# Cross-attention on Trainium2: value products of two key tiles together, three banks for scores and two for row maxima

## The chip, the cores and the metric

The kernel runs on one core of one Trainium2 chip. The metric is the time of one execution on the device, in microseconds (us). The profile is one execution taken by the hardware profiler; all times within it are counted from the start of its span. Engines are named as in the profile: PE is TensorE (PEld its weight loads), DVE is VectorE, ACT is ScalarE, POOL is GpSimd, SP is SyncE.

## What is computed

One decoder layer: self-attention with 32 heads, cross-attention with 16 heads, and a mixture of 64 experts plus a shared one, with a layer norm behind each. The change touches the cross-attention, 4 batches of 256 queries against 1601 keys of a context: the first 257 keys are of one kind ("image"), the other 1344 of another ("text", cut at a length per batch). Each kind has its own softmax, and the two results are added:

```python
def attention(q, k, v, kv_mask=None):
    s = jnp.einsum('bqhd,bkhd->bhqk', q, k) * SCALE
    if kv_mask is not None:
        s = jnp.where(kv_mask[:, None, None, :], s, jnp.float32(-1000000000.0))
    p = jax.nn.softmax(s, axis=-1)
    return jnp.einsum('bhqk,bkhd->bqhd', p, v)
...
img_x = attention(q, k_img, v_img)
txt_x = attention(q, k, v, kv_mask)
out = (txt_x + img_x).reshape(b, -1, DIM)
return out @ w_o.T + b_o
```

A softmax needs the maximum of each row of scores. The kernel computes the products of queries and keys twice: once with the queries on the partitions, to take the row maxima, and once with the keys on the partitions and the maxima already subtracted, for the exponentials.

## The kernel before

The cross-attention runs through 16 **quarters**: 4 batches `b` times 4 groups `g` of 4 heads. A quarter goes through 13 key tiles of 128 keys (the last has 65) in 13 **tile steps** `t`. For each key tile PE makes the *scores* of two pairs of heads (`scores`, two matmuls and one PSUM bank a pair, `score[0]` and `score[1]`), ACT turns each pair into exponentials in SBUF (`exponentials`, a ring of 6 pairs, `probs`), and PE multiplies these with the values (`weigh_values`: for each of 4 heads a float32 matmul with a 128x32 weight, the four side by side in four strips of 32 columns of the array, accumulated in the bank `outs` over all tiles). Key tile 2 holds the boundary between the two kinds of keys and needs two such blocks.

Meanwhile the maxima of the *next* quarter are taken: 32 *products for the maxima* (`max_chunk`: 8 of 257 columns, then 24 of 448), each in one PSUM bank of a ring of `RING = 3` (`wide[0]` to `wide[2]`), and each reduced by DVE (`maximum`), which frees the bank. The first `LEAD = 3` of them are issued at tile step 11 of the quarter ahead, and the other 29 at tile steps 0 to 9 (`chunks_at`: two at step 0, three at each of the others). At step 10 DVE puts the maxima together (`write_maxima`), at step 11 PE turns them into place (`turn_maxima`), and DVE copies the turned queries (`copy_queries`), with which the next quarter's scores begin; in DVE's queue the reduces of the three leading products stand behind that copy.

Between these, at the end of a tile step, PE does *preparation* for the next batch, in `prepare`, at steps fixed by tables (`KEY_STEP`, `FILL_STEP` and so on, counted from 0 to 51 over the four quarters of a batch): projections of keys, turning of key tiles, projection of queries, and in the fourth quarter one projection of values a step (`project_values`). All of them use the bank `work`, that is `wide[3]`. The last batch has no next one, so its quarters have no such preparation. At fixed steps PE also turns the outputs of the quarter before (`turn_outputs`, step 3) and, in a batch's first quarter, finishes the batch before (`turn_attn`, `project_out`, `turn_x2`).

Each engine runs its own instruction stream in order, as written in the kernel, and waits on semaphores: a score pair waits for the exponentials that last used its bank, a product for the maxima for the reduce that last used its bank, a value product for its tile's exponentials. The experts follow the last quarter; some of their work is already in it (`last_quarter`). `turn_comb` in it turns the router's weights into a free bank (`turned_bank`).

## Time and profile before

| | |
|---|---|
| time, median of 3 runs | 1224.93 us (1224.44 to 1225.16) |
| profiled execution, its own time | 1223.97 us |
| its span in the trace | 1222.2 us |
| cross-attention's 16 quarters in the trace | 447.9 to 930.0 us |
| PE busy, share of the span | 1133.4 us, 93% |
| DVE busy | 842.6 us, 69% |
| ACT busy | 572.1 us, 47% |
| POOL busy | 523.4 us, 43% |
| granted TensorE clock, mean | 0.982 |

Busy time is the union of an engine's instructions; a busy PE is not PE at its peak, since matmuls overlap and their ends are modelled. So the distance from the start of one group of matmuls to the start of the next says more than their durations do.

### The profile page before, as it was taken

The page shows a single profiled execution, that of the slowest core. Times are in us where ns is not written, and L with a number is a line of the kernel's source. Part 1 is how long each engine was busy: PE and PEld are TensorE (multiplying, and loading weights), DVE is VectorE, ACT ScalarE, POOL GpSimd, SP SyncE. Part 2 cuts the span into 40 slices and gives each one's busy share as a digit, 9 for nine tenths or more (in the row PEclk, how much of TensorE's full clock was granted, in tenths as well). Part 3 has the DMA queues.
Part 4 walks back from the last instruction along what each step waited for, and adds up shares of the span by engine and source line. Part 5 has one row for each costly group of instructions (what it writes and reads, how often), then busy time and mean ns, then how long its engine had stood idle before and what let it go on. Part 6 is the DMA issues. An engine that isn't in the chain of part 4 may idle for free.

```text
span 1222.2 us, 20622 instructions
## 1 busy us (share of the span) xinstructions
PE 1133.4 (93%) x7220; PEld 709.9 (58%) x7220; DVE 842.6 (69%) x1619; ACT 572.1 (47%) x1472; POOL 523.4 (43%) x695
## 2 busy tenths in 40 slices
PE   5999999999988679999999999999999999999996
PEld 2555555555556425545554655455445788888885
DVE  4866866866855567765877577756767767767766
ACT  1641641641732425565556555655666333333331
POOL 4754754654644516640566046710001334334343
PEclk9999999999998869999999999999999999999999
DMA  9000000000102493257113831282103333333311
GB/s 354 11 10 1 10 9 1 9 10 1 50 1 46 114 152 62 58 86 115 40 48 67 112 64 40 62 105 42 42 14 97 120 121 112 99 120 111 101 63 44
DMA packets 57362, 83.21 MB, mean 68 GB/s; under 512 B 9416, under 2 KB 34954, under 8 KB 57140
## 3 DMA queue, kind: packets, MB, share of 16 engines
q1 hardware_dynamic: 32564, 62.39, 23.6%
q10 hardware_dynamic: 24704, 19.60, 5.0%
q8 instruction: 55, 0.90, 0.3%
q14 instruction: 39, 0.32, 0.1%
HBM read 70.70 MB, written 11.27 MB: 67 GB/s over the span
## 4 chain that ended last, share of the span: by engine, by line
PE 53%; DVE 8%; ACT 3%; issue 2%; DMA 2%; POOL 0%; SPq 0%; ACTq 0%; POOLq 0%; DVEq 0%
PE outs L1697 8%; PE wide L846 8%; PE wide L1555 7%; PE xscore L1675 6%; PE wide L1641 6%; PE wide L872 4%; DVE mx_part L1937 4%; PE outs L846 4%; PE xturn L846 3%; PE xscore L872 3%; ACT probs L2302 2%; DMA key_parts<-k_parts 1%; DVE k_rest L1910 1%; PE xturn L1659 1%; PE xturn L1714 1%
## 5 line engine op out<-in xcount | busy, mean ns | idle before, releaser
L2302 ACT ACTIVATE probs<-xscore 128x512 f32<-128x512 f32 (+1 forms) x416 | 225.2, 596 | 119.1 <-PE xscore L1675 112.7
L1937 DVE TENSOR_REDUCE mx_part<-wide 128x1 f32<-128x448 f32 x384 | 214.3, 616 | 55.0 <-PE wide L1641 54.7
L1113 POOL TENSOR_TENSOR act_w<-prod,mix_w 128x512 f32<-128x512 f32 x66 | 107.0, 1622 | 183.7 <-DVE prod L1017 183.7
L1675 PE MATMUL xscore<-qTx,kTx 128*128 128x256 bf16 (+1 forms) x832 | 132.9, 276 | 12.1 <-ACT probs L2302 9.0
L1697 PE MATMUL outs<-probs,v 128*32 128x256 f32 (+2 forms) x1792 | 142.4, 392 | 0.1
L1641 PE MATMUL wide<-kTx,qT 128*128 128x448 bf16 (+1 forms) x512 | 126.8, 345 | 16.4 <-DMA kTx<-key_parts 11.0
L598 ACT ACTIVATE probs<-score,negm 128x128 f32<-128x128 f32 (+1 forms) x256 | 104.1, 419 | 60.8 <-DVE negm L391 52.5
L542 POOL TENSOR_TENSOR probs<-probs,rden 128x256 f32<-128x256 f32 (+1 forms) x128 | 103.7, 840 | 59.4 <-DVE rden L407 59.4
L513 POOL TENSOR_TENSOR y_sin<-hT,sin 128x256 f32<-128x256 f32 x80 | 93.6, 1189 | 75.0 <-DVE hT L434 74.1
L1675 PEld LDWEIGHTS xscore<-qTx,kTx 128*128 128x128 bf16 (+1 forms) x832 | 71.5, 99 | 72.8 <-ACT probs L2302 49.0
L1555 PE MATMUL wide<-w_kv,ctxT 128*128 128x256 f32 (+1 forms) x360 | 98.3, 398 | 8.6 <-issue 5.8
L846 PE MATMUL wide<-h_parts,w_parts 128*128 128x512 f32 x420 | 103.6, 394 | 0.4 <-DVE gated L1009 0.4
L414 DVE COPY probsT<-turn 128x768 f32<-128x768 f32 x64 | 60.2, 941 | 48.4 <-PE turn L276 48.4
L846 PEld LDWEIGHTS wide<-h_parts,w_parts 128*128 128x128 f32 x420 | 78.4, 188 | 19.1 <-issue 1.2
L1555 PEld LDWEIGHTS wide<-w_kv,ctxT 128*128 128x128 f32 (+1 forms) x360 | 60.6, 186 | 36.4 <-issue 22.6
L1641 PEld LDWEIGHTS wide<-kTx,qT 128*128 128x128 bf16 x512 | 49.7, 99 | 50.7 <-DVE mx_part L1937 20.7
L1697 PEld LDWEIGHTS outs<-probs,v 128*32 128x32 f32 (+2 forms) x1792 | 35.2, 107 | 66.5 <-issue 45.2
L391 DVE TENSOR_REDUCE negm<-score 128x2 f32<-128x256 f32 (+1 forms) x128 | 64.9, 547 | 7.7 <-PE score L264 7.6
L1937 DVE TENSOR_REDUCE mx<-wide 128x1 f32<-128x257 f32 x128 | 46.5, 417 | 33.4 <-PE wide L1641 33.4
L1170 ACT ACTIVATE th<-wide 128x512 f32<-128x512 f32 x35 | 20.9, 598 | 100.6 <-PE wide L846 100.6
L1009 DVE SCALAR_TENSOR_TENSOR gated<-th,wide 128x512 f32<-128x512 f32 x35 | 24.1, 688 | 61.3 <-ACT th L1170 61.3
L936 DVE TENSOR_TENSOR w_parts<-weights,w_parts 128x768 fp32r<-128x768 f32 x33 | 62.0, 1878 | 0.2 <-ACT w_parts L1145 0.2
(211 smaller groups left out, 2029.3 us busy)
## 6 DMA issues: line engine op xcount, KB each, us to landing
mix_w<-mix_rows SPq DMA_DIRECT2D x66, 256.0 KB, 3.3
kTx<-key_parts SPq DMA_DIRECT2D x72, 200.1 KB
weights<-in_pairs SPq DMA_DIRECT2D x33, 384.0 KB, 3.0
key_parts<-k_parts ACTq DMA_DIRECT2D x24, 384.0 KB, 3.9
shared<-in_qkv_wT ACTq DMA_DIRECT2D x3, 1024.0 KB, 9.6
ctxT<-in_ctxT SPq DMA_DIRECT2D x3, 896.0 KB, 6.8
kTx<-key_parts SPq DMA_DIRECT2D x24, 104.1 KB, 3.6
kTx<-key_parts SPq DMA_DIRECT2D x24, 96.0 KB
```

The lines of the kernel that those rows point to most:

```text
L513: op = nc.gpsimd.tensor_tensor(y_sin[:, i % 3, :].rearrange("p (h d) -> p h d", d=DH)[:, :, lo:lo + DH // 2], y[:, i % 3, :].rearrange("p ...
L542: op = nc.gpsimd.tensor_tensor(p, p, rden[:, g % 3, q, two].unsqueeze(2).broadcast_to([P, HEADS_H, hi - lo]), ALU.mult)
L598: op = nc.scalar.activation(probs[:, h % PROB_SLOTS, side, lo:hi], score[:, h % 2, side, lo:hi], ACT.Exp, bias=negm[:, g % 3, q, m:m + 1], ...
L846: mm = nc.tensor.matmul(bank[:, :], self.w_parts[slot][:, w, lo:lo + P], self.h_parts[c][:, h, k, :], start=(k == 0 and i == 0), stop=(k = ...
L872: mm = self.nc.tensor.matmul(self.y_banks[c][d][:, :], self.w_parts[slot][:, w, lo:lo + P], self.act_parts[:, par, a, :], start=(first and ...
L1113: self.nc.gpsimd.tensor_tensor(self.act_w[:, par, :], self.prod[:, par, :], self.mix[c][:, slot, :], ALU.mult)\
L1555: mm = nc.tensor.matmul(out[0:n, 0:D], keys, w, start=(i == 0), stop=(i == len(parts) - 1))
L1641: nc.tensor.matmul(max_bank(b, g, i)[:, 0:cols], qT0[:, h, q * P:(q + 1) * P], kT[:, h, lo:lo + cols], start=True, stop=True).then_inc(wid ...
L1675: mm = nc.tensor.matmul(score[pair][0:n, e * T:(e + 1) * T], kT[:, g * GH + j, t * P:t * P + n], qT[:, g % 2, j, :], start=True, stop=True)
L1697: mm = nc.tensor.matmul(outs[32 * j:32 * j + V_COLS, side_, :], v1[0:rows, v_tile, g * GH + j, :], probs[0:rows, (slot + j // 2) % 6, j % ...
L1937: nc.vector.tensor_reduce(mx_part[:, q, e, c - 1:c] if c else mx[:, q, e, 0:1], max_bank(b, g, i)[:, 0:cols], AX_X, ALU.max).then_inc(mx_r ...
L2302: nc.scalar.activation(probs[0:n, m % 6, :, :].rearrange("p e t -> p (e t)"), score[pair][0:n, :], ACT.Exp).then_inc(exp_done, 1)
```

## The change

Within a quarter the order on PE becomes: scores of the first pair, one product for the maxima, scores of the second pair, one product. At an even tile step the remaining (third) product follows at once, and no value product. At an odd tile step the value products of this tile and of the one before follow, and then the third product. Step 12 has its value product alone. The scores take their banks in turn from three (`score[0]`, `score[1]`, `wide[2]`), so the ring of the maxima has two (`RING = 2`). The ring of exponentials grows from 6 pairs to 8, and ACT's wait for the value products moves one tile further back to match. The projections of values begin one step later, at step 40 instead of 39, with two at step 51; their copies on ACT move likewise. The router's turned weights go to other banks, with one wait more. `LEAD`, `SPAN` and DVE's code are as they were.

```diff
     def turned_bank(self, part, j):
-        return self.y_banks[1][1] if part else self.y_banks[0][j // 4]
+        return self.y_banks[1][1] if part else (self.gu_banks[0][1], self.y_banks[0][1])[j // 4]
...
     LEAD = 3
-    RING = 3
+    RING = 2
     SPAN = 10
...
+    PROB_RING = 8
...
+        score_ring = (score[0][:, :], score[1][:, :], wide[:, 2, :])
...
+        def score_bank(b, m):
+
+            return score_ring[(b * N_S + m) % len(score_ring)]
...
-                for pair in range(2):
+                for pair in pairs:
                     m = (g * K_TILES + t) * 2 + pair
-                    pe.wait_ge(exp_done, at(b, N_S, max(m - 1, -b * N_S)))
+                    pe.wait_ge(exp_done, at(b, N_S, max(m - 2, -b * N_S)))
...
-                if step >= (N_GROUPS - 1) * K_TILES:
-                    project_values(b, step - (N_GROUPS - 1) * K_TILES)
+                if step > (N_GROUPS - 1) * K_TILES:
+                    project_values(b, step - (N_GROUPS - 1) * K_TILES - 1)
+                if step + 1 == N_GROUPS * K_TILES:
+                    project_values(b, K_TILES - 1)
...
                 scores(b, g, 0)
                 for t in range(K_TILES):
-                    if t + 1 < K_TILES:
-                        scores(b, g, t + 1)
-                    for i in chunks_at(t):
-                        max_chunk(*following, i)
-                    weigh_values(b, g, t)
+                    maxima = list(chunks_at(t))
+                    early = maxima[0:2] if t + 1 < K_TILES else []
+                    for pair in range(2):
+                        if t + 1 < K_TILES:
+                            scores(b, g, t + 1, (pair,))
+                        for i in early[pair:pair + 1]:
+                            max_chunk(*following, i)
+                    if t % 2 == 0:
+                        for i in maxima[len(early):]:
+                            max_chunk(*following, i)
+                    if t % 2 or t + 1 == K_TILES:
+                        for u in range(t - t % 2, t + 1):
+                            weigh_values(b, g, u)
+                    if t % 2:
+                        for i in maxima[len(early):]:
+                            max_chunk(*following, i)
                     if t == T_OUT and (b or g):
                         turn_outputs(*before(b, g))
...
             def last_quarter(b, g):
...
-                    weigh_values(b, g, step)
+                    if step % 2 or step + 1 == K_TILES:
+                        for u in range(step - step % 2, step + 1):
+                            weigh_values(b, g, u)
...
                 experts.pe_gate(gate, 0, 0, (1,))
+                pe.wait_ge(experts.comb_copied, -(-experts.PARTS[0][1] // 4))
                 experts.pe_up(up, 0, 0, (0,))
...
                     if pair == 0:
-                        act.wait_ge(pv_done, at(b, N_PV, max(g * K_TILES + t - 2, -b * N_PV)))
+                        act.wait_ge(pv_done, at(b, N_PV, max(g * K_TILES + t - 3, -b * N_PV)))
...
                 copy_outputs(b, g)
                 if b + 1 < B and g + 1 == N_GROUPS:
+                    copy_values(b + 1, K_TILES - 2)
                     copy_values(b + 1, K_TILES - 1)
```

The rows below are PE's instruction order, in which L1675 (L1681 in the changed kernel) is a score matmul, L1641 (L1647) a product for the maxima, L1697 (L1703) a value product, L1555 (L1561) a projection of values, L1659 (L1665) the turn of the maxima, and L1621 (L1627) a turn of queries. First PE at tile steps 4 and 5 of a batch's fourth quarter, before:

```order
L1675 MATMUL xscore<-qTx,kTx 128x256 x4
L1641 MATMUL wide<-kTx,qT 128x448 x3
L1697 MATMUL outs<-probs,v 32x256 x4
L1555 MATMUL wide<-w_kv,ctxT 128x256 x2
L1675 MATMUL xscore<-qTx,kTx 128x256 x4
L1641 MATMUL wide<-kTx,qT 128x448 x3
L1697 MATMUL outs<-probs,v 32x256 x4
L1621 MATMUL xturn<-ident_bf,q_stack 128x128 x8
```

The same two steps in the changed kernel:

```order
L1681 MATMUL xscore<-qTx,kTx 128x256 x2
L1647 MATMUL wide<-kTx,qT 128x448
L1681 MATMUL wide<-qTx,kTx 128x256 x2
L1647 MATMUL wide<-kTx,qT 128x448 x2
L1561 MATMUL wide<-w_kv,ctxT 128x256 x2
L1681 MATMUL xscore<-qTx,kTx 128x256 x2
L1647 MATMUL wide<-kTx,qT 128x448
L1681 MATMUL xscore<-qTx,kTx 128x256 x2
L1647 MATMUL wide<-kTx,qT 128x448
L1703 MATMUL outs<-probs,v 32x256 x8
L1647 MATMUL wide<-kTx,qT 128x448
L1627 MATMUL xturn<-ident_bf,q_stack 128x128 x8
```

The first step's value products have moved into the second step, a score pair in `wide` is the third bank, and at the first step the second and the third product for the maxima stand next to each other ahead of the projection. Then PE at the end of a quarter without preparation (tile steps 10 to 12 and the first scores of the next quarter), before:

```order
L1675 MATMUL xscore<-qTx,kTx 128x256 x4
L1697 MATMUL outs<-probs,v 32x256 x4
L1675 MATMUL xscore<-qTx,kTx 65x256 x4
L1697 MATMUL outs<-probs,v 32x256 x4
L1659 MATMUL xturn<-ident_bf,q_stack 128x128 x8
L1641 MATMUL wide<-kTx,qT 128x257 x3
L1697 MATMUL outs<-probs,v 32x256 x4
L1675 MATMUL xscore<-qTx,kTx 128x256 x8
```

and in the changed kernel:

```order
L1681 MATMUL wide<-qTx,kTx 128x256 x2
L1681 MATMUL xscore<-qTx,kTx 128x256 x2
L1681 MATMUL xscore<-qTx,kTx 65x256 x2
L1681 MATMUL wide<-qTx,kTx 65x256 x2
L1703 MATMUL outs<-probs,v 32x256 x8
L1665 MATMUL xturn<-ident_bf,q_stack 128x128 x8
L1647 MATMUL wide<-kTx,qT 128x257 x3
L1703 MATMUL outs<-probs,v 32x256 x4
L1681 MATMUL xscore<-qTx,kTx 128x256 x4
```

The value products of tiles 10 and 11 have come together; the turn of the maxima and the three leading products behind it (L1641, L1647) stand as they stood, ahead of the last tile's value product and the next quarter's scores.

## Rows read from the trace of the kernel before

**Rows 1.** The page: share of the span by engine

```profile
PE 1133.4 (93%) x7220; PEld 709.9 (58%) x7220; DVE 842.6 (69%) x1619; ACT 572.1 (47%) x1472; POOL 523.4 (43%) x695
```

**Rows 2.** PE's waits in the 16 quarters: us, times, longest

```profile
PE xscore L1675 <- ACT probs L2302: 9.0, 16, 0.7
...
PE wide L1641 <- DVE mx_part L1937: 2.1, 11, 0.4
```

**Rows 3.** Timeline, fourth quarter, two steps: start, length, engine, count [idle before]

```profile
680.50 1.03 PE L1555 MATMUL wide<-w_kv,ctxT 128*128 128x256 f32 x4
681.36 0.60 PE L1675 MATMUL xscore<-qTx,kTx 128*128 128x256 bf16 x4
...
681.80 0.73 PE L1641 MATMUL wide<-kTx,qT 128*128 128x448 bf16 x3
...
682.19 1.69 DVE L1937 TENSOR_REDUCE mx_part<-wide 128x1 f32<-128x448 f32 x3 [1.34 <-PE wide L1641]
682.46 0.64 PE L1697 MATMUL outs<-probs,v 128*32 128x256 f32 x8
683.03 1.13 PE L1555 MATMUL wide<-w_kv,ctxT 128*128 128x256 f32 x4
...
684.00 0.60 PE L1675 MATMUL xscore<-qTx,kTx 128*128 128x256 bf16 x4
```

**Rows 4.** Timeline, first quarter of a batch, behind the output projection at step 7

```profile
595.70 0.60 PE L1675 MATMUL xscore<-qTx,kTx 128*128 128x256 bf16 x4
...
598.31 1.67 DVE L1937 TENSOR_REDUCE mx_part<-wide 128x1 f32<-128x448 f32 x3
...
598.98 0.36 PE L1641 MATMUL wide<-kTx,qT 128*128 128x448 bf16 x1
599.51 0.36 PE L1641 MATMUL wide<-kTx,qT 128*128 128x448 bf16 x1 [0.17 <-DVE mx_part L1937]
...
600.24 0.61 DVE L1937 TENSOR_REDUCE mx_part<-wide 128x1 f32<-128x448 f32 x1
```

**Rows 5.** Timeline: twelve strip matmuls of self-attention; two value blocks of tile 2

```profile
237.43 2.79 PE L287 MATMUL proj<-probsT,v 128*64 128x512 f32 x12 [0.20 <-DVE probsT L414]
...
240.16 0.87 PE L276 MATMUL turn<-ident,probs 128*128 128x128 f32 x6
...
615.38 1.20 PE L1697 MATMUL outs<-probs,v 1*32 1x256 f32 x16
```

**Rows 6.** Timeline, seam of two quarters without preparation, from the turn of maxima

```profile
883.77 0.62 PE L1659 MATMUL xturn<-ident_bf,q_stack 128*128 128x128 bf16 x8
...
885.04 1.08 DVE L1937 TENSOR_REDUCE mx<-wide 128x1 f32<-128x257 f32 x3
885.22 0.61 PE L1675 MATMUL xscore<-qTx,kTx 128*128 128x256 bf16 x4
...
885.85 2.17 ACT L2302 ACTIVATE probs<-xscore 128x512 f32<-128x512 f32 x4
886.50 0.88 PE L1675 MATMUL xscore<-qTx,kTx 128*128 128x256 bf16 x4 [0.66 <-ACT probs L2302]
```

**Rows 7.** Timeline: turns of key tiles (L1589), DVE's `k_rest`, the key projection behind

```profile
600.90 0.66 PE L1589 MATMUL wide<-ident,kn 128*128 128x128 f32 x4
...
602.97 1.13 PE L1555 MATMUL wide<-w_kv,ctxT 128*128 128x256 f32 x4 [0.40 <-DVE k_rest L1910]
...
621.70 0.66 PE L1589 MATMUL wide<-ident,kn 128*128 128x128 f32 x4
...
623.41 0.68 DVE L1910 TENSOR_TENSOR k_rest<-wide,k_parts 128x512 f32<-128x512 f32 x1
```

**Rows 8.** Timeline, last quarter: value blocks of tiles 4 and 9

```profile
919.06 0.64 PE L1697 MATMUL outs<-probs,v 128*32 128x256 f32 x8
...
925.43 0.64 PE L1697 MATMUL outs<-probs,v 128*32 128x256 f32 x8
```

**Rows 9.** Timeline, seam of two batches: ACT's copy of the last values

```profile
574.66 0.38 ACT L2290 ACTIVATE v<-wide 65x256 f32<-65x256 f32 x1 [0.38 <-PE wide L1555]
```

**Rows 10.** Windows at the start of the maxima: busy us by engine, then PEclk

```profile
440.00:445.00 5.00, 3.72 (x7) 0.70 (x7) 4.93 (x11) 0.00 (x0) 0.00 (x0) 0.50 1.02 141
```

More of the change, by code:

```diff
@@ L1273, in cross_attention_and_experts @@
         probs_base = nc.sbuf_base
-        probs = sb("probs2", [P, 6, 2, T])
+        probs = sb("probs2", [P, PROB_RING, 2, T])
         weighed = Room(nc, probs_base, nc.sbuf_base)
@@ L1661, in turn_maxima, with scores @@
                 mm.then_inc(mturn_done, 1)
-            def scores(b, g, t):
+            def scores(b, g, t, pairs=(0, 1)):
                 n = SIZE[t]
-                if t == 0:
+                if t == 0 and 0 in pairs:
                     pe.wait_ge(qT_copied, at(b, N_GROUPS, g + 1))
@@ L1669, in scores @@
                         pe.wait_ge(kb_ready, at(b, K_TILES, K_TILES))
-                for pair in range(2):
+                for pair in pairs:
                     m = (g * K_TILES + t) * 2 + pair
-                    pe.wait_ge(exp_done, at(b, N_S, max(m - 1, -b * N_S)))
+                    pe.wait_ge(exp_done, at(b, N_S, max(m - 2, -b * N_S)))
                     for e in range(2):
                         j = 2 * pair + e
-                        mm = nc.tensor.matmul(score[pair][0:n, e * T:(e + 1) * T], kT[:, g * GH + j, t * P:t * P + n],
+                        mm = nc.tensor.matmul(score_bank(b, m)[0:n, e * T:(e + 1) * T], kT[:, g * GH + j, t * P:t * P + n],
                                               qT[:, g % 2, j, :], start=True, stop=True)
@@ L1697, in weigh_values @@
                         mm = nc.tensor.matmul(outs[32 * j:32 * j + V_COLS, side_, :], v1[0:rows, v_tile, g * GH + j, :],
-                                              probs[0:rows, (slot + j // 2) % 6, j % 2, :], start=first, stop=last)
+                                              probs[0:rows, (slot + j // 2) % PROB_RING, j % 2, :], start=first, stop=last)
                 mm.then_inc(pv_done, 1)
@@ L2298, in exponentials @@
                     if pair == 0:
-                        act.wait_ge(pv_done, at(b, N_PV, max(g * K_TILES + t - 2, -b * N_PV)))
+                        act.wait_ge(pv_done, at(b, N_PV, max(g * K_TILES + t - 3, -b * N_PV)))
                     if not b and not g and t == 0:
                         act.wait_ge(rows_out, 32)
-                    nc.scalar.activation(probs[0:n, m % 6, :, :].rearrange("p e t -> p (e t)"), score[pair][0:n, :],
+                    nc.scalar.activation(probs[0:n, m % PROB_RING, :, :].rearrange("p e t -> p (e t)"), score_bank(b, m)[0:n, :],
                                          ACT.Exp).then_inc(exp_done, 1)
@@ L2336, in prepare @@
                     copy_qT0(b, TURN_Q_STEP.index(step))
-                if step >= (N_GROUPS - 1) * K_TILES:
-                    copy_values(b, step - (N_GROUPS - 1) * K_TILES)
+                if step > (N_GROUPS - 1) * K_TILES:
+                    copy_values(b, step - (N_GROUPS - 1) * K_TILES - 1)
             def quarter(b, g):
```

## The prediction

> **What bounds the kernel now.** I read the page first: PE is busy 93% of the span, DVE 69%, ACT 47% [rows 1]. Then PE's waits within the 16 quarters: the largest are 9.0 us for exponentials, 16 times, once at the head of each quarter, and the products for the maxima wait for DVE only 2.1 us [rows 2]. So PE sets the end of the cross-attention, and what PE gains or waits there moves the experts behind it one for one. The timeline of two steps in a batch's fourth quarter shows what a step costs, start to start [rows 3]: scores 0.44 us (681.36 to 681.80, so 0.22 a pair), three products for the maxima 0.66, the value block 0.57, the projection 0.97. A single product lasts 0.36 [rows 4] and three together 0.73, so they follow each other every 0.19, and 0.66 holds 0.57 of products and 0.09 for going over to the value block.
>
> **What is saved.** (S1) In each quarter six value blocks no longer stand alone: 16 x 6 = 96 visits fewer. Each gives back the 0.09 of going in. What a block spends besides streaming shows in self-attention, where twelve matmuls in strips of 64 columns, in six waves of 512 columns, take 2.73 us to the next instruction (237.43 to 240.16) [rows 5]; a value block is two waves of 256 in 0.57. The 2560 further columns cost 2.16, so 512 columns stream in 0.43, and 0.14 of each 0.57 is paid once a visit. Against that, the two blocks of tile 2 take 1.20 where one takes 0.64: the second costs 0.56 and nothing is saved [rows 3, 5]. There the strip form changes between the blocks (1*32, then 128*32), in a pair mostly not, so I take the wave row: 0.23 a visit, 96 x 0.23 = 22.1. The other end is 0.09, which makes the sum 13.4 worse.
>
> The Trainium skill (TensorEngine Tiling (Array Packing), Key Properties) says that changing the tiling mode drains TensorE, while changing only the tile doesn't. By it two blocks of one form run on without a drain, as I take it, and tile 2's change of form pays one; a pair whose second block has fewer rows would be open.
>
> (S2) A float32 projection behind a value block takes 0.97, behind other work 0.86 (680.50 to 681.36) [rows 3]: its first weight load shows. By the tables some 56 projections of keys, values, queries and outputs now stand behind a product for the maxima: 56 x 0.11 = 6.2. (S3) At a quarter's head the second tile's scores wait 0.66 for the first exponentials [rows 6]. The third bank lets half of them through, and the rest is then paced by exponentials of 0.54 (four in 2.17); walking the first steps with these numbers, I get 0.4 back in the 10 quarters without a turn of key tiles at step 0, and nothing in the 6 with one, where DVE's `k_rest` stands in front of the reduces: 4.0. (S4) The last quarter takes 1.27 a tile (919.06 to 925.43, five tiles) [rows 8], while its exponentials need 2 x 0.55: 0.17 for nine tiles, 1.5. Sum saved: 33.8.
>
> **What is added.** (C1) With two banks the third product of an even step waits for the first one's reduce. DVE starts 0.39 behind a product (681.80 to 682.19) [rows 3], reduces for 0.61, and PE starts 0.06 behind the end (598.31 + 0.61 to 598.98) [rows 4]: 1.06 us. Without the wait the third would follow the first after product, score pair and product, 0.19 + 0.22 + 0.19 = 0.60. So PE stands still for 0.46, and the projection and the next scores are queued behind it. This falls at steps 2, 4, 6 and 8 of 15 quarters: 60 x 0.46 = 27.6. At odd steps the pair of value blocks covers it.
>
> (C2) `LEAD` stays 3 with two banks. From the turn of the maxima at 883.77 DVE first copies the queries, then reduces the leading products from 885.04, three in 1.08, so 0.36 each; the next quarter's scores start at 885.22 [rows 6]. The third leading product now waits for the first reduce, to 885.04 + 0.36 + 0.06 = 885.46; itself (0.11, 257 of 448 columns), going over and the last value block bring the scores to 886.23 instead of 885.22, 1.0 later. Nothing covers it, since every later instruction of PE is behind it: 14 quarters, 14.0.
>
> (C3) The reduces follow every 0.54 (three in 1.69 [rows 3], the last 0.61), the products of an odd step every 0.41. Where an even step ends without preparation, the next two products wait 0.13 each: 18 pairs of steps, 4.9. (C4) DVE work in front of a reduce, which three banks hid and two don't. After the output projection DVE is at the residual until 598.31, 2.61 behind the scores at 595.70: the third product starts at 598.98 instead of 596.52 (595.70 + 0.22 + 0.60), 2.0 beyond C1. Before lost 0.7 there a step later, where products followed every 0.53 instead of 0.19 (598.98, 599.51), so 3 x 1.3 = 3.9. After a turn of key tiles at an even step, `k_rest` ends 2.39 behind the turn's start where the outputs' normalization is also in DVE's queue (621.70 to 623.41 + 0.68), and 2.01 without it (602.97 less 0.06, from 600.90) [rows 7]; with the reduce behind it and 0.06 the odd step's third product can start 3.06 or 2.68 after the turn, and PE is there after 0.5 for the turn, 0.82 for scores and products and 1.09 for the pair of blocks, 2.4: 6 x 0.66 + 3 x 0.28 = 4.8. Together 8.7. (C5) The key projection at step 10 needs `k_rest` of the turn at step 9, 2.07 us after it (600.90 to 602.97, with 0.40 of idle) [rows 7]. The value block that stood between moves behind it: 0.8 more, six times, 4.8. (C6) Two projections of values at step 51 share one bank, so the second waits for ACT's copy of the first, 0.38 [rows 9] and two hand-overs: 0.6, three times, 1.8. (C7) The first 32 products run at two banks from the start: two reduces (1.07) still cover the cycle of 1.06, some more at the lower clock there: 1.0. Sum added: 62.8. Before's own waits for DVE, 2.1 [rows 2], lie in the same places and are not paid twice; 0.7 of them is already taken off in C4, so 1.4 goes off here: 61.4.
>
> The other edits cost nothing. The wait for the router's turned weights is covered by the value blocks of tiles 10 to 12 and the turn of the outputs, which lie between the turn and the product that waits; without that cover it would be one DVE copy, of the order of a reduce (0.61). The longer ring of exponentials only loosens a wait.
>
> **Sum.** 1223.97 + 61.4 - 33.8 = 1251.6 against the profiled execution's own time (span 1222.2); the median is 0.96 higher, so I say 1252.
>
> **The rivals.** (R1) *Nothing is saved within a pair*, since each block pays its 0.14 as in tile 2: 13.4 more, 1265. For it speaks the only row with two blocks in a row, against it the waves of self-attention [rows 5]. (R2) *DVE's other work is covered*, and C3 to C7 are nothing: then 27.6 + 14.0 - 33.8 = 7.8, 1232. For it: DVE has a third of its time free [rows 1]; against it: the reduce is needed within a microsecond, not on average. (R3) *Faster*: one mechanism, that going from bfloat16 products to float32 strips and back costs more than the gaps show, because a busy PE hides it. It decides from 0.23 + 27.6 / 96 = 0.52 a visit; at 0.66, the whole block and its entry, the time is 1251.6 - 96 x 0.43 = 1210. Against it: streaming alone is 0.43 of the 0.57. (R4) *The clock falls* in the quarters without preparation, where PE would wait a fifth of the time. Where DVE paced the products from 440 to 445 us, the granted clock was 0.50, that is 1.2 of 2.4 GHz [rows 10]. A quarter lasts 30 us on average (482 in 16); three of them with PE's work twice as long, two thirds of it hidden under the waits, add 30: 1282. Against it: PE had stood idle just before that stretch, and here it never pauses for a microsecond but at the seams. The Trainium skill (TensorE: Matmul & The Clock Gate, section on psum-queue depth-cycling) tells of a kernel whose PE idled briefly between groups as it cycled through banks, and whose clock swung between two levels; this change makes such gaps.
>
> **How the numbers follow.** Forecast 0.60, R1 0.13, R2 0.12, R4 0.04, faster (R3) 0.07, within 0.2% of before 0.04 (a measurement of this kernel tells no less). The range takes in the bounds of S1 and of C3 to C7: 1232 to 1266, which leaves out the clock, faster and the same, 0.15. Slower: 0.60 + 0.13 + 0.12 + 0.04 = 0.89.
>
> **What would show it.** Right: PE's waits for DVE's reduces grow from 2.1 us to about 30, in singles of 0.3 at even steps and 0.9 behind each turn of the maxima (the trace counts a wait from a product's modelled end, 0.17 behind the point where the next could start, so 0.46 shows as 0.3); a pair of value blocks takes about 1.0 from start to next, not 1.14; the wait at the head falls below 0.66. Wrong: the third products start without a wait, or value pairs take much less than 1.0. The forecast fails on the fast side if PE's waits for DVE stay under 15 us in sum.

## The result, and the profile after

The changed kernel takes 1259.78 us (median of four runs, 1258.82 to 1261.09), the kernel before 1225.05 beside it: a ratio of 1.0279 [1.0261, 1.0298], slower by 34.7 us where 27 were forecast. The profiled execution of after took 1261.09 us with a span of 1259.3.

The page's first part (busy us, share of the span, instructions) answers to [rows 1]: PE is busy for less time, and stands still for more.

```profile
PE 1126.9 (89%) x7220; PEld 722.4 (57%) x7220; DVE 854.9 (68%) x1619; ACT 568.5 (45%) x1472; POOL 522.2 (41%) x695
```

Where that falls is seen by windows over the 16 quarters. The first row is before, the second after: stretch, its length, then busy us of PE, PEld, DVE, ACT and POOL, granted clock, DMA share, GB/s.

```profile
447.86:930.00 482.14, 462.81 (x3906) 248.72 (x3906) 338.73 (x763) 291.99 (x613) 175.71 (x346) 1.00 0.38 66
```

```profile
454.46:967.04 512.58, 452.63 (x3907) 260.13 (x3906) 348.54 (x762) 288.31 (x613) 174.66 (x344) 0.99 0.35 62
```

The quarters last 30.4 us longer; the work behind them takes the same 292 us in both. PE's idle time there grew from 19.3 to 60.0 us. Its waits in that stretch (us in total, times, longest) name the releaser, where [rows 2] had 9.0 us of exponentials and 2.1 of reduces:

```profile
PE wide L1647 <- DVE mx_part L1959: 26.5, 66, 2.2
PE wide L1647 <- DVE mx L1959: 17.2, 21, 0.9
PE wide L1561 <- DVE k_rest L1932: 5.9, 6, 1.0
PE xscore L1681 <- ACT probs L2324: 4.3, 16, 0.3
PE wide L1681 <- ACT probs L2324: 1.9, 7, 0.3
PE wide L1561 <- ACT v L2312: 1.4, 3, 0.5
```

A fourth quarter shows both sides of the change in two steps; the timeline of PE answers to [rows 3].

```profile
704.15 0.35 PE L1647 MATMUL wide<-kTx,qT 128*128 128x448 bf16 x1
704.43 1.07 PE L1703 MATMUL outs<-probs,v 128*32 128x256 f32 x16
705.43 0.36 PE L1647 MATMUL wide<-kTx,qT 128*128 128x448 bf16 x1
...
707.22 0.35 PE L1647 MATMUL wide<-kTx,qT 128*128 128x448 bf16 x1
707.41 0.38 PE L1681 MATMUL wide<-qTx,kTx 128*128 128x256 bf16 x2
707.63 0.35 PE L1647 MATMUL wide<-kTx,qT 128*128 128x448 bf16 x1
708.29 0.36 PE L1647 MATMUL wide<-kTx,qT 128*128 128x448 bf16 x1 [0.31 <-DVE mx_part L1959]
708.49 1.03 PE L1561 MATMUL wide<-w_kv,ctxT 128*128 128x256 f32 x4
```

The pair of value blocks takes 1.00 us to the next product (704.43 to 705.43), where two single ones take 2 x 0.57. The third product of the even step starts 1.07 behind the first (707.22 to 708.29), though its place was free 0.19 behind the second, at 707.82: PE loses 0.47, shown as 0.31 of idle. The projection and the next scores are queued behind it.

The seam of two quarters, which answers to [rows 6], from the turn of the maxima:

```profile
919.36 0.62 PE L1665 MATMUL xturn<-ident_bf,q_stack 128*128 128x128 bf16 x8
919.82 0.38 PE L1647 MATMUL wide<-kTx,qT 128*128 128x257 bf16 x2
921.10 0.28 PE L1647 MATMUL wide<-kTx,qT 128*128 128x257 bf16 x1 [0.90 <-DVE mx L1959]
921.31 0.64 PE L1703 MATMUL outs<-probs,v 65*32 65x256 f32 x8
921.88 0.39 PE L1681 MATMUL xscore<-qTx,kTx 128*128 128x256 bf16 x2
```

From turn to scores it is 2.52 us (before 883.77 to 885.22: 1.45), so the third leading product costs 1.07.

### The profile page after: what moved, and what is told of

It reads as the page before. It is cut to its first block, busy times and chain, and to the rows that moved or that the text cites. A ratio compares the mean times of both kernels' runs of the same rounds, so it can differ in the third digit from the quotient of the medians.

```text
span 1259.3 us, 20622 instructions
## 1 busy us (share of the span) xinstructions
PE 1126.9 (89%) x7220; PEld 722.4 (57%) x7220; DVE 854.9 (68%) x1619; ACT 568.5 (45%) x1472; POOL 522.2 (41%) x695
## 4 chain that ended last, share of the span: by engine, by line
PE 50%; DVE 12%; ACT 3%; issue 2%; DMA 2%; POOL 1%; SPq 0%; POOLq 0%; DVEq 0%; ACTq 0%
PE wide L846 7%; PE outs L1703 7%; PE wide L1647 6%; PE wide L1561 6%; DVE mx_part L1959 5%; PE wide L872 4%; PE outs L846 3%; PE xturn L846 3%; PE xscore L872 3%; PE xscore L1681 3%; PE wide L1681 2%; ACT probs L2324 2%; DMA key_parts<-k_parts 2%; DVE k_rest L1932 1%; DVE qTx L1988 1%
## 5 line engine op out<-in xcount | busy, mean ns | idle before, releaser
L1959 DVE TENSOR_REDUCE mx_part<-wide 128x1 f32<-128x448 f32 x384 | 220.7, 620 | 66.9 <-PE wide L1647 65.7
L1647 PE MATMUL wide<-kTx,qT 128*128 128x448 bf16 (+1 forms) x512 | 176.5, 351 | 61.0 <-DVE mx_part L1959 28.7
L2324 ACT ACTIVATE probs<-xscore 128x512 f32<-128x512 f32 (+1 forms) x278 | 158.1, 601 | 99.1 <-PE xscore L1681 99.0
L1647 PEld LDWEIGHTS wide<-kTx,qT 128*128 128x128 bf16 x512 | 49.4, 98 | 146.5 <-DVE mx_part L1959 88.7
L1703 PE MATMUL outs<-probs,v 128*32 128x256 f32 (+2 forms) x1792 | 122.2, 386 | 0.0
L1681 PE MATMUL xscore<-qTx,kTx 128*128 128x256 bf16 (+1 forms) x556 | 104.1, 277 | 5.1 <-ACT probs L2324 4.3
L1561 PE MATMUL wide<-w_kv,ctxT 128*128 128x256 f32 (+1 forms) x360 | 96.0, 392 | 13.5 <-DVE k_rest L1932 5.9
L2324 ACT ACTIVATE probs<-wide 128x512 f32<-128x512 f32 (+1 forms) x138 | 83.1, 602 | 32.2 <-PE wide L1681 32.1
L1561 PEld LDWEIGHTS wide<-w_kv,ctxT 128*128 128x128 f32 (+1 forms) x360 | 63.7, 189 | 26.6 <-DVE k_rest L1932 7.5
L1959 DVE TENSOR_REDUCE mx<-wide 128x1 f32<-128x257 f32 x128 | 51.9, 421 | 36.1 <-PE wide L1647 34.1
L1703 PEld LDWEIGHTS outs<-probs,v 128*32 128x32 f32 (+2 forms) x1792 | 45.0, 108 | 50.2 <-issue 31.0
L1681 PEld LDWEIGHTS xscore<-qTx,kTx 128*128 128x128 bf16 (+1 forms) x556 | 52.1, 100 | 36.4 <-ACT probs L2324 14.0
```

The lines of the kernel that those rows point to most:

```text
L1561: mm = nc.tensor.matmul(out[0:n, 0:D], keys, w, start=(i == 0), stop=(i == len(parts) - 1))
L1647: nc.tensor.matmul(max_bank(b, g, i)[:, 0:cols], qT0[:, h, q * P:(q + 1) * P], kT[:, h, lo:lo + cols], start=True, stop=True).then_inc(wid ...
L1681: mm = nc.tensor.matmul(score_bank(b, m)[0:n, e * T:(e + 1) * T], kT[:, g * GH + j, t * P:t * P + n], qT[:, g % 2, j, :], start=True, stop ...
L1703: mm = nc.tensor.matmul(outs[32 * j:32 * j + V_COLS, side_, :], v1[0:rows, v_tile, g * GH + j, :], probs[0:rows, (slot + j // 2) % PROB_RI ...
L1959: nc.vector.tensor_reduce(mx_part[:, q, e, c - 1:c] if c else mx[:, q, e, 0:1], max_bank(b, g, i)[:, 0:cols], AX_X, ALU.max).then_inc(mx_r ...
L2324: nc.scalar.activation(probs[0:n, m % PROB_RING, :, :].rearrange("p e t -> p (e t)"), score_bank(b, m)[0:n, :], ACT.Exp).then_inc(exp_done, 1)
```

## The experiments

Twelve kernels ran, each timed beside the kernel before on the same chip. "Quarters" is the sum over the 16 quarters in the profiled execution, from the first score product to the last value product.

| kernel | us | ratio to before, interval | quarters, us |
|---|---|---|---|
| before | 1223.8 to 1226.3 (medians) | 1 | 482.1 |
| the change | 1259.8 | 1.0279 [1.0261, 1.0298] | 512.6 |
| pairs alone | 1237.0 | 1.0086 [1.0070, 1.0103] | 493.4 |
| dealing alone | 1220.8 | 0.9967 [0.9954, 0.9980] | 477.3 |
| banks alone | 1332.7 | 1.0886 [1.0865, 1.0907] | 588.1 |
| pairs and dealing, old banks | 1224.9 | 0.9988 [0.9979, 0.9998] | 481.6 |
| banks and dealing, no pairs | 1244.5 | 1.0144 [1.0127, 1.0161] | 498.8 |
| change, lead of two | 1244.7 | 1.0150 [1.0130, 1.0170] | 497.8 |
| change, third product late | 1250.7 | 1.0207 [1.0185, 1.0230] | 505.2 |
| change, third product at odd steps only | 1244.4 | 1.0140 [1.0123, 1.0157] | 504.7 |
| before, short reduces | 1214.7 | 0.9901 [0.9882, 0.9920] | 473.7 |
| change, short reduces | 1214.2 | 0.9896 [0.9880, 0.9913] | 473.4 |
| change, short reduces, lead of two | 1203.5 | 0.9827 [0.9812, 0.9842] | 461.5 |
| pairs and dealing at chosen places, old banks | 1216.2 | 0.9934 [0.9920, 0.9948] | 472.5 |

### The parts by themselves

**Pairs alone**, on the kernel before (with eight buffers for the exponentials and the value projections a step later, as in the change):

```
-                    weigh_values(b, g, t)
+                    if t % 2 or t + 1 == K_TILES:
+                        for u in range(t - t % 2, t + 1):
+                            weigh_values(b, g, u)
```

> The kernel before with only the value products of two key tiles together (and what that forces: eight probability buffers, the value projections one step later). Scores stay in two banks, maxima in three, and a step's products for the maxima stand together. My theory (0.23 us saved for each of 96 visits to the value products, 22.1 us; 0.11 us for each of some 28 float32 projections that now follow a product for the maxima, 3 us; 0.4 us lost in the last quarter less than thought, 1.8 us for the value projections that stand together): 1225 falls to 1200 to 1204. Rival, that a pair saves nothing by itself and the waits in the changed kernel are merely smaller than summed: 1225 to 1228. Rival, the pair saves twice as much, as its price was read from rows that do not stand alone: 1180 to 1190.

Measured: 1237.0. All three theories missed: the pairs alone cost 11 us. The larger part of it is in the waits for exponentials (before: 9.0 us, 16 times):

```profile
PE xscore L1676 <- ACT probs L2309: 22.1, 42, 1.0
```

A step without a value block is over before ScalarE has done two exponentials, and with two banks the next scores need both. In the quarters the waits for `k_rest` grew too, by 3.5 us (2.4 to 5.9), and those for reduces by 2.5 (2.1 to 4.6). The timeline of a quarter without preparation shows waits of two kinds:

```profile
904.63 0.88 PE L1676 MATMUL xscore<-qTx,kTx 128*128 128x256 bf16 x4
905.34 0.62 PE L1642 MATMUL wide<-kTx,qT 128*128 128x448 bf16 x2
906.13 0.36 PE L1642 MATMUL wide<-kTx,qT 128*128 128x448 bf16 x1 [0.17 <-DVE mx_part L1944]
906.42 1.07 PE L1698 MATMUL outs<-probs,v 128*32 128x256 f32 x16
907.42 0.61 PE L1676 MATMUL xscore<-qTx,kTx 128*128 128x256 bf16 x4
```

The scores at 904.63, behind a step without a value block, take 0.71 to the next instruction, not 0.44. The products at 906.13 and 908.67 wait for reduces: VectorE shows no pause from 904.38 to 911.81, in which it also normalizes the outputs of the quarter before (0.96 us). In such a stretch VectorE had no time to give: in the kernel before, this window (columns as above) has it busy for 6.62 of 6.86 us, more than PE.

```profile
898.00:904.86 6.86, 6.51 (x57) 2.72 (x56) 6.62 (x13) 4.12 (x8) 0.00 (x0) 1.00 0.00 0
```

**Dealing alone**, on the kernel before (`scores` takes the pair as an argument, not shown):

```
-                    if t + 1 < K_TILES:
-                        scores(b, g, t + 1)
-                    for i in chunks_at(t):
+                    maxima = list(chunks_at(t))
+                    early = maxima[0:2] if t + 1 < K_TILES else []
+                    for pair in range(2):
+                        if t + 1 < K_TILES:
+                            scores(b, g, t + 1, (pair,))
+                        for i in early[pair:pair + 1]:
+                            max_chunk(*following, i)
+                    for i in maxima[len(early):]:
                         max_chunk(*following, i)
                     weigh_values(b, g, t)
```

> The kernel before with the dealing alone: the first product for the maxima between the two score pairs of a step, the second behind them, the third behind that; value blocks singly, banks as before. My theory: scores and products for the maxima have one weight and tile shape, so the order between them costs nothing and, with TensorE busy all the time, saves nothing: 1223 to 1229. Rival, that the dealing gave the 12 us by which the kernel with the old banks beats the kernel with the pairs alone, whatever the value blocks do: 1212 to 1217.

Measured: 1220.8, between the two: the dealing saves 3 us by itself, 2 below my theory's range, and not the 12 by which pairs with dealing beat the pairs alone. In two quarters without preparation (860.97 to 908.96 before) the steps that took 1.76 us from scores to scores take 1.68, as they do with short reduces below. I read that as the reduces being fed more evenly, which no row shows directly.

**Banks alone** (scores in three, maxima in two; the edit is the change with the old loop of `quarter`, so the last quarter, which has no maxima, keeps its pairs, and the eight buffers and later projections of values stay):

> The move of the bank alone: scores in three, maxima in two, three leading products, value blocks singly, and a step's products for the maxima in a row as before. My theory (a product needs the reduce of the product two before it, 1.06 us later): in a row the third comes 0.38 us behind the first and waits 0.68 us, at some 150 places, 100 us, beside 14.9 us at the heads, less 5 us that the third score bank saves there: 1225 becomes 1315 to 1340. Dealing is then what made the move bearable: the kernel with banks and dealing stood at 1244.5. Rival, that the wait hangs on VectorE's load and not on the distance, so that the order matters little: 1240 to 1255.

Measured: 1332.7, as the first theory says. The row of three in a step with preparation:

```profile
897.21 0.54 PE L1647 MATMUL wide<-kTx,qT 128*128 128x448 bf16 x2
898.37 0.35 PE L1647 MATMUL wide<-kTx,qT 128*128 128x448 bf16 x1 [0.62 <-DVE mx_part L1948]
```

The third product starts 1.16 behind the first instead of 0.38. Preparation doesn't help, as it stands behind the product that waits.

### Two parts together

**Pairs and dealing with the old banks**: the change, edited as follows.

```
-    RING = 2
+    RING = 3
...
-        score_ring = (score[0][:, :], score[1][:, :], wide[:, 2, :])
+        score_ring = (score[0][:, :], score[1][:, :])
...
-                    pe.wait_ge(exp_done, at(b, N_S, max(m - 2, -b * N_S)))
+                    pe.wait_ge(exp_done, at(b, N_S, max(m - 1, -b * N_S)))
```

> The changed kernel with the banks of before: scores in two, maxima in three; the pairs and the single dealing stay. My theory (the loss is that of the ring of two, pairs and dealing cost nothing): no wait of 1 us behind the lead, no waits behind the third product, and the head of a quarter waits for the exponentials as before: 1198 to 1206, the same as the kernel with the pairs alone within 4 us. Rival, that the dealing itself costs, since a product for the maxima now stands between the two score pairs and TensorE changes its form more often: 16 times 10 places at 0.1 us, 14 to 16 us more than the kernel with the pairs alone, 1214 to 1220. Rival, that the loss is in neither (pairs save nothing): above 1225.

Measured: 1224.9, level with before. So undoing the banks gives back the whole loss of 35 us, but no gain is left: my theory had the place of the loss right and the worth of the third score bank wrong. PE's waits of this kernel:

```profile
PE xscore L1681 <- ACT probs L2324: 22.7, 41, 1.4
PE wide L1561 <- DVE k_rest L1932: 5.9, 6, 1.0
```

Against the kernel before that is 13.7 us more for exponentials and 3.5 more for `k_rest`; in the changed kernel, with three score banks, the exponentials take 6.2. With pairs at every place, the third score bank is thus worth 16.5 us of waits for exponentials.

**Banks and dealing, value blocks singly** (the last quarter keeps its pairs): the change, edited as follows.

```
-                    if t % 2 == 0:
-                        for i in maxima[len(early):]:
-                            max_chunk(*following, i)
-                    if t % 2 or t + 1 == K_TILES:
-                        for u in range(t - t % 2, t + 1):
-                            weigh_values(b, g, u)
-                    if t % 2:
-                        for i in maxima[len(early):]:
-                            max_chunk(*following, i)
+                    weigh_values(b, g, t)
+                    for i in maxima[len(early):]:
+                        max_chunk(*following, i)
```

> The changed kernel with the value products of each key tile by themselves again (two score products, two products for the maxima dealt singly, the value block, the third product): the banks stay as changed. My theory: the 22.1 us of the pairs are lost, and the 27.6 us that the third product waits at even steps are gone, since a value block now stands in front of every third product; the wait behind the lead (14.9), behind the residual and the gate's work, and the start-up stay: 1259.8 + 22.1 - 27.6 = 1254, range 1248 to 1258. Rival, that pairs save nothing: 1232 (the waits of the third product go, and nothing is lost). Rival, that the third product waits as before behind a value block of one tile: 1276 to 1282.

Measured: 1244.5, 3.5 us under my range, and far from both rivals (1232, 1276 to 1282). The third product now always has a value block in front of it, and the waits for `k_rest`, which I had not counted, are back at 2.4 us from 5.9. Taking the pairs out of the changed kernel makes it 15 us faster. It does not follow that a pair saves nothing. The two steps of the fourth quarter shown above take 5.61 us here from scores to scores:

```profile
695.33 0.38 PE L1681 MATMUL wide<-qTx,kTx 128*128 128x256 bf16 x2
...
700.94 0.38 PE L1681 MATMUL xscore<-qTx,kTx 128*128 128x256 bf16 x2
```

In the change they take 5.84 (703.52 to 709.36), of which 0.47 is the third product's wait. Without that wait the pair would be 0.24 shorter.

### Single waits

**A lead of two** (`LEAD = 3` becomes `LEAD = 2` in the change):

> The changed kernel with two leading products for the maxima in place of three; the product taken out of the lead is dealt to the last of the ten steps. My theory (the third leading product waits 1.06 us behind the reduce of the first, since the ring has two banks): the 14 waits of 1.06 us, 14.9 us together, go; the product that is dealt later comes behind the others and costs a wait of 0 to 0.3 us each, so 1259.8 falls to 1245 to 1249. Rival, that these waits are only moved (the queue of reduces is as long as before, and the products behind the lead wait for it): 1257 to 1260. In the trace the waits of that product on mx_part lose the 14 near 1.06 us.

Measured: 1244.7, 15.1 us less than the change; 14.9 were expected from the wait alone, so the product that is dealt later costs nothing.

**The third product of an even step behind the preparation**:

```
-                    if t % 2 == 0:
-                        for i in maxima[len(early):]:
-                            max_chunk(*following, i)
...
                         prepare(b + 1, g * K_TILES + t)
+                    if t % 2 == 0:
+                        for i in maxima[len(early):]:
+                            max_chunk(*following, i)
```

> The changed kernel with the third product of an even step issued behind that step's preparation for the next batch in place of directly behind the second. My theory: where preparation stands there (about 25 of the 60 places), the 0.46 us of waiting lies beside it, 11 us; some 14 projections follow a score product again and not one for the maxima, 1.5 us back; reduces that come later hold up the residual's work by up to 0.5 us at six places: 1259.8 falls to 1249 to 1254. Rival, that the third product's wait is VectorE's own load and not the distance to the product two before it: no change, 1257 to 1261.

Measured: 1250.7, 9.1 us less, inside my range. Waits on `mx_part` fell, over the span, from 28.7 us to 15.0: the wait goes wherever other work of PE stands in it.

**Third products at odd steps alone** (`LEAD = 2`, `SPAN = 12`, and `T_WRITE`, `T_TURN` 11 and 12):

> The changed kernel with two leading products, and the other thirty dealt over twelve steps in place of ten, so that an even step has two and only an odd step, behind its pair of value blocks, a third; writing and turning the maxima move one step back, to steps 11 and 12. My theory: the kernel with two leading products stands at 1244.7; the waits at even steps (27 us) go, and the turn of the maxima, which now stands at the end of the quarter, makes the next quarter's start wait 0.5 to 1.5 us at 15 places (8 to 22 us): 1226 to 1240, likeliest 1232. Rival, that the third product's waits only move to the first two products of the next step, since VectorE is nearly full: 1244 or more. Rival, that the later turn is covered: 1218, below the kernel before.

Measured: 1244.4, no better than the lead of two alone, and above my range. Over the span the waits for reduces fell from 49.3 us in the change to 15.3, but the turn of the maxima, which needs six short operations of VectorE behind the last reduce, is now waited for at every quarter:

```profile
PE xturn L1665 <- DVE q_stack L1979: 22.7, 16, 2.6
PE wide L1647 <- DVE mx_part L1959: 8.2, 19, 1.5
PE wide L1647 <- DVE mx L1959: 7.1, 10, 2.6
```

That is 1.4 us each, and the next scores wait 6.5 us more, at 10 places, for the copied queries: 1.8 a quarter within the quarters, beyond the 0.5 to 1.5 I gave. The clock fell as well. In this profiled execution it did so above all in the last quarter, which is 6 us too long by it (below), and eight other quarters behind the first had 0.94 to 0.99. The mean clock of the other three executions was 0.973 to 0.975, where the lead of two had 0.977 to 0.979, so some of the 1244.4 is the clock's; how much was not isolated.

### Without the wait: short reduces

These kernels reduce 64 columns of each bank, so their maxima are those of fewer keys.

```
-                nc.vector.tensor_reduce(mx_part[:, q, e, c - 1:c] if c else mx[:, q, e, 0:1], max_bank(b, g, i)[:, 0:cols],
+                nc.vector.tensor_reduce(mx_part[:, q, e, c - 1:c] if c else mx[:, q, e, 0:1], max_bank(b, g, i)[:, 0:64],
```

The kernel before:

> The kernel before with the same short reduces (64 columns, so the output differs). My theory: TensorE hardly waits for the maxima there (7 us of delays in the quarters), although VectorE is busy 96% of the time in the quarters without preparation; TensorE's own work stays: 1226 falls by 4 to 9, to 1217 to 1222. Rival, that VectorE is already a bound of the kernel before, so that every stall of TensorE there is VectorE's: a fall by 20 or more, to 1205 or below.

The change:

> The changed kernel, in which the reduce of each product for the maxima reads only the first 64 columns of its bank (the maxima are then those of 64 keys in each piece, so the output differs). A reduce of 0.62 us becomes one of about 0.2 us, and a bank is free again some 0.4 us sooner. My theory, as amended by the kernels with the old banks (the pairs save only while scores have three banks, and all of the net loss is the wait for the two banks of the maxima): most of the 62 us of delays behind the reduces goes, the wait behind the residual and the copies stays in part: 1259.8 falls by 52 to 62, to 1198 to 1208, well below the kernel before with the same short reduces. Rival, that pairs with three score banks save nothing: not below the kernel before with short reduces, 1217 to 1222. Rival, that the exponentials take over as the bound, with waits of the scores on ScalarE of 15 us or more in place of 6: 1210 to 1220.

The change with a lead of two as well:

> The changed kernel with the short reduces of 64 columns (so the output differs) and two leading products. With short reduces the changed kernel stands at 1214.2 and still waits 19 us for VectorE at products for the maxima; the 0.9 us at each of 14 heads of a quarter is the third leading product. My theory: these 12.6 us go, 1200 to 1204, 10 to 15 us under the kernel before with short reduces (1214.7); this is what pairs with three score banks save once the maxima do not hold them up. Rival, that pairs save nothing and only the heads gain: 1209 to 1215.

Measured: 1214.7, 1214.2 and 1203.5. The first two are level and both outside what I expected (below 1217, above 1208). The kernel before gains 8.5 us in its quarters, though its waits for reduces there come to 2.1 as shown: VectorE cost it more than its waits tell. The change falls by 45.5 us, to a time that the rival of the exponentials gave, but they still take 6.2 us of waits; it keeps 19.5 us of waits at products for the maxima, most of them at the third leading product, whose bank's reduce stands behind the copy of the queries. Without that wait the quarters of the third kernel are 12.2 us shorter than those of the kernel before with the same reduces (473.7 and 461.5). The two were timed on different chips; by their ratios to before the difference is some 9 us. As this kernel has pairs, dealing and a third score bank, the sum does not say what the pairs alone give. A quarter without preparation shows what the pairs save when nothing holds them. Before, with short reduces, two steps:

```profile
890.41 0.61 PE L1675 MATMUL xscore<-qTx,kTx 128*128 128x256 bf16 x4
890.86 0.73 PE L1641 MATMUL wide<-kTx,qT 128*128 128x448 bf16 x3
891.52 0.64 PE L1697 MATMUL outs<-probs,v 128*32 128x256 f32 x8
...
893.78 0.28 PE L1675 MATMUL xscore<-qTx,kTx 128*128 128x256 bf16 x1
```

The change with short reduces, also two steps:

```profile
891.04 0.38 PE L1681 MATMUL xscore<-qTx,kTx 128*128 128x256 bf16 x2
...
891.67 0.63 PE L1647 MATMUL wide<-kTx,qT 128*128 128x448 bf16 x2
892.13 0.38 PE L1681 MATMUL wide<-qTx,kTx 128*128 128x256 bf16 x2
...
893.04 1.07 PE L1703 MATMUL outs<-probs,v 128*32 128x256 f32 x16
894.05 0.36 PE L1647 MATMUL wide<-kTx,qT 128*128 128x448 bf16 x1
894.25 0.38 PE L1681 MATMUL xscore<-qTx,kTx 128*128 128x256 bf16 x2
```

890.41 to 893.78 is 3.37 us, 891.04 to 894.25 is 3.21. Of the third product's wait, 0.08 is left even here (two products from 891.67 take 0.46, not 0.38), so a pair saves 0.16 + 0.08 = 0.24, as in the fourth quarter above.

### A version that is faster than both

With the banks of before, the tiles to be paired are chosen by place, and dealing stands only there:

```
+    PAIRED = ((1, 2, 3, 4), (0, 1, 2, 4), (1,), (0, 1, 2, 3, 4))
...
+                    paired = b + 1 < B and t // 2 in PAIRED[g]
```

> The banks of before (scores two, maxima three). Two tiles are paired, and the products for the maxima dealt between their scores, only at places where the kernel with the old banks was quicker than the kernel before by the starts of the scores: tiles 2 to 9 of each first quarter of a batch, 0 to 5, 8 and 9 of the second, 2 and 3 of the third, 0 to 9 of the fourth; nowhere in the last batch. At every other tile the order is that of before. My theory (a pair is worth 0.1 to 0.5 us where preparation for the next batch covers the scores' wait for the exponentials, and costs where it does not): the differences at these places sum to 14 us, so 1226 falls to 1211 to 1216. Rival, that the stalls only move to the places that are not paired any more: 1220 to 1226.

Measured: 1216.2 us, 0.9934 [0.9920, 0.9948] of before, just outside my range. The quarters lost 9.6 us, not the 14 that the places sum to, and the start-up moved the other way by 2. Dealing alone took 1220.8 on the same chip, so pairs at these places give 4.6 us beyond it, with two score banks. The places are those where float32 projections, or turns of tiles, fill the time that the scores would wait: exponentials stand at 10.8 us, 19 times (before 9.0, 16).

## Why the prediction was right, and where it was off

**C1, the third product at even steps**, and **C2, the third leading product**: 0.46 and 1.0 a place were forecast; the rows above have 0.47 and 1.07. Undoing the lead gave 15.1 us for C2's 14.0. Banks alone, and the late third product, show that it is the distance to the product two before it that decides, and what PE has in between.

The waits of products for the maxima in the quarters come to 87 with 43.7 us (the first, 0.7, lies ahead of the first scores), where the prediction looked for about 30. Counted with 0.17 more each, as the prediction does, they are 57.7, against 2.1 + 11 x 0.17 = 4.0 before: 53.7 added, where 53.8 were forecast for **C1 to C4**. That the sums agree is luck, as two terms differ and cancel. C2's 14 waits are 15.0. C1 is right (60 waits, 28.1 for 27.6, without what the residual adds at three of them), and the residual added 5.3 where 6.0 were forecast, ahead of what the kernel before lost there. But the third products of odd steps behind a turn of key tiles, in **C4**, cost 9.3 at 12 places where 4.8 were forecast at 9. And **C3** is not in the count, since a wait of 0.13 is shorter than the 0.17 that the trace leaves out. It is there, as in this quarter without preparation:

```profile
927.72 0.38 PE L1681 MATMUL xscore<-qTx,kTx 128*128 128x256 bf16 x2
928.07 0.36 PE L1647 MATMUL wide<-kTx,qT 128*128 128x448 bf16 x1
```

The product follows the scores by 0.35, where it followed by 0.22 in the step above (707.41 to 707.63). In the trace of after, 58 products at the full clock start 0.05 to 0.26 later behind their scores than the others, with no wait shown: 7.5 us in all. The kernel before has 3 us of such delays. So some 58 were added by my estimate, 4 to 5 more than forecast.

**C5 and C6**: `k_rest` grew by 3.5 (from 2.4) where 4.8 were forecast: 0.58 a place instead of 0.8, about the value block that no longer stands between. The values' copy cost 1.4 where 1.8 were forecast.

**S1 and S2** as a sum follow from the rest: some 58 + 3.5 + 1.4 were added in the quarters, which became 30.4 longer, so about 33 were saved of the 33.8, an estimate too; going by the shown waits alone it would be 28. For S1 alone the rows have 0.24 a pair where 0.23 was taken; S2 was not isolated. The Trainium skill (TensorEngine Tiling (Array Packing), Key Properties) has the drain at a change of tiling mode and none at a change of tile alone; the trace agrees, with 1.00 for a pair against 2 x 0.57, and 0.24 a pair without waits. Rival R1 (nothing saved within a pair) is out by these rows.

**S4, the last quarter**, was the saving that failed: 0.4 us (21.04 to 20.61) in place of 1.5. **S3**, the heads, stands in PE's waits for exponentials, 9.0 to 6.2 us, 2.8 in place of 4.0.

**C7, the start-up**, was mis-sized: 1.0 forecast, 6.6 between the two profiled executions (447.86 and 454.46). Of it, 2.5 have arisen by the first product for the maxima (421.38 and 423.94), nearly all in the first projections of self-attention, which the change doesn't touch. From there to the first scores it is 26.5 us before and 30.5 after. Over all profiled kernels with full reduces, one execution each, this stretch takes 26.2 to 28.3 with three banks for the maxima (five kernels, 26.9 on average) and 28.4 to 30.5 with two (six, 29.2). With short reduces it is 25.4 with three, 25.5 and 24.9 with two. So about 2 us belong to the ring of two and its reduces. C7 with C4 and C2 makes up most of the 7.8 us by which the 1252 fell short.

**R4, the clock**, was not what cost the time. By windows the granted clock was 1.00 in 14 of the 16 quarters, those without preparation among them, for which R4 was feared. (The very first has 0.94, before the change too.) The first quarters of the second and the third batch do the same work, and differ (columns as above):

```profile
589.07:624.96 35.89, 30.54 (x253) 18.22 (x252) 26.38 (x57) 17.47 (x40) 16.79 (x31) 1.00 0.20 35
727.21:764.69 37.48, 32.22 (x253) 18.94 (x252) 26.47 (x57) 17.58 (x40) 16.72 (x31) 0.95 0.17 32
```

In both, PE waits for the reduce behind the residual, 2.23 us in the one, 2.24 in the other. Behind the second wait the clock was 0.51:

```profile
751.77 0.42 PE L1647 MATMUL wide<-kTx,qT 128*128 128x448 bf16 x1 [2.24 <-DVE mx_part L1959]
751.99 1.91 PE L1561 MATMUL wide<-w_kv,ctxT 128*128 128x256 f32 x4
```

```profile
751.90:754.00 2.10, 2.10 (x7) 1.45 (x7) 1.02 (x3) 0.00 (x0) 1.33 (x2) 0.51 0.00 0
```

The projection took 1.91 instead of 1.03, and the quarter 1.6 us more. The Trainium skill's section on psum-queue depth-cycling (TensorE: Matmul & The Clock Gate) has a clock that swings between its levels in a kernel that idles between groups; the trace of after does not show that: behind the first quarter the clock fell once, behind one of the 86 waits for the maxima's banks.

The prediction was silent on one thing that the experiments show: it put the third score bank at the heads only (S3). With pairs at every place and two score banks nothing is gained (1224.9, and 1220.8 with dealing alone); without the bank their saving is spent on waits for exponentials, except at places where other work covers these (1216.2). As the change brings pairs and bank at once, the sum didn't miss it. Nor did it count what VectorE costs the kernel before: [rows 2] show 2.1 us of waits, and short reduces took 8.5 off its quarters.

## What to carry to other kernels

Price a bank on both sides: what its old user waits without it (here product, reduce and hand-over, 1.07 us, less what PE has to do in between), and what its new user can do only with it. Before work is gathered into longer blocks on the busiest engine, look at the engines beside it in that window: one with 6.62 us of work in 6.86 can't follow a faster PE. Count waits by starts, not by idle time alone: many waits of 0.13 us show nowhere in a list of waits, and make some microseconds. The same edit can pay at places where other work fills the wait and cost where nothing does, so choose by place.

## What was unexpected of the hardware

A busy share over the span hid a bound: VectorE is busy 69% in the whole and 96% in the 6.86 us shown above, beside a PE that is as full (95%). Over the whole quarter around that stretch (885.22 to 908.96) VectorE is busy 79%.

The granted clock fell after one pause of 2.24 us and not after one of 2.23. In the kernel with third products at odd steps it stood at 1.00, was 0.68 in a window in which PE was busy 3.08 of 5 us, and 0.50 (1.2 of 2.4 GHz) behind it, though PE was then busy all the time:

```profile
920.00:925.00 5.00, 4.60 (x46) 1.75 (x38) 3.62 (x8) 2.44 (x5) 0.00 (x0) 1.00 0.01 3
925.00:930.00 5.00, 3.08 (x19) 1.58 (x20) 3.59 (x9) 2.18 (x5) 0.00 (x0) 0.68 0.00 0
930.00:935.00 5.00, 5.00 (x31) 3.38 (x30) 0.00 (x0) 1.23 (x3) 0.00 (x0) 0.50 0.24 79
```

Its last quarter took 26.80 us in place of 20.61.
